# DLRM tower: one more embedding feature looked up by matmul in the first pair of chunks, one less gathered

**Profile.** The page is one execution under the profiler, slowest core; times in us unless marked ns, Lnnn a source line. Parts: engine busy times, 40 slices in busy tenths (PEclk is TensorE's granted clock), DMA queues, the critical chain, the costliest instruction groups (busy, mean ns, idle before and its releaser), DMA issues.

```text
span 363.7 us, 8224 instructions
## 1 busy us (share of the span) xinstructions
PE 337.2 (93%) x3376; PEld 287.7 (79%) x3376; DVE 202.7 (56%) x477; ACT 202.7 (56%) x265; POOL 247.4 (68%) x246
## 2 busy tenths in 40 slices
PE   0797999792999999999999999999999999999996
PEld 0676787681988888898898888887898888889885
DVE  0885997661406887336436787434444888155111
ACT  3286688672473566664473556674473565775111
POOL 5877877777777777777777777777777777730000
PEclk9998999998899999999999999999999999999999
DMA  6999384354254325236226433225227521214410
GB/s 155 249 254 241 104 248 126 100 131 121 61 136 133 86 52 137 66 81 167 60 71 177 111 100 86 66 72 156 77 61 162 140 65 44 55 39 119 109 41 1
DMA packets 46181, 40.55 MB, mean 111 GB/s; under 512 B 29067, under 2 KB 40323, under 8 KB 46145
## 3 DMA queue, kind: packets, MB, share of 16 engines
q1 hardware_dynamic: 38465, 24.29, 26.1%
q0 software_dynamic: 7680, 15.74, 17.1%
HBM read 34.25 MB, written 5.76 MB: 110 GB/s over the span
## 4 chain that ended last, share of the span: by engine, by line
PE 71%; POOL 20%; issue 6%; DMA 2%; ACT 0%; DVE 0%; POOLq 0%; DVEq 0%
PE oh_ps L517 31%; POOL rows L349 20%; PE mlp_ps L553 14%; PE dot_ps L535 12%; PE mlp_ps L562 8%; PE tr_ps L501 6%; DMA rows<-tbl_dram,idx_sb 2%; DMA idx_sb<-idx_dram 0%; ACT feat L372 0%; DVE h L461 0%; DVE h L458 0%; POOLq L344 0%; DVEq L99 0%
## 5 line engine op out<-in xcount | busy, mean ns | idle before, releaser
L349 POOL DMA_INDIRECT rows<-tbl_dram,idx_sb x240 | 246.9, 1029 | 74.5 <-issue 71.6
L442 DVE TENSOR_SCALAR onehot<-ids_bc 125x512 fp32r<-125x512 int16 x352 | 139.6, 448 | 39.5 <-PE oh_ps L517 23.6
L517 PE MATMUL oh_ps<-onehot,table_hi 125*128 125x512 f32 x352 | 114.4, 407 | 11.2 <-DVE onehot L442 11.1
L517 PE MATMUL oh_ps<-onehot,table_lo 125*128 125x512 f32 x352 | 110.6, 396 | 0.0
L372 ACT ACTIVATE feat<-tr_ps 128x512 f32<-128x512 f32 x60 | 74.2, 1236 | 31.8 <-PE tr_ps L501 31.2
L379 ACT ACTIVATE feat<-oh_ps 128x512 f32<-128x512 f32 x44 | 53.3, 1212 | 64.0 <-PE oh_ps L517 62.8
L517 PEld LDWEIGHTS oh_ps<-onehot,table_hi 125*128 125x128 f32 x352 | 65.0, 193 | 23.4 <-issue 11.8
L517 PEld LDWEIGHTS oh_ps<-onehot,table_lo 125*128 125x128 f32 x352 | 67.5, 192 | 14.8
L535 PE MATMUL dot_ps<-feat 128*54 128x52 f32 x2048 | 59.6, 217 | 3.9 <-issue 2.0
L535 PEld LDWEIGHTS dot_ps<-feat 128*54 128x54 f32 x2048 | 56.5, 133 | 8.4 <-issue 5.0
L451 DVE COPY dots<-dot_ps 54x416 f32<-54x416 f32 x56 | 33.3, 594 | 44.3 <-PE dot_ps L535 43.4
(11 more groups left out here) (24 smaller groups left out, 57.9 us busy)
## 6 DMA issues: line engine op xcount, KB each, us to landing
ids_bc<-ids_t_dram SPq DMA_DIRECT2D x44, 128.0 KB, 3.4
dots_scratch<-dots SPq DMA_DIRECT2D x28, 175.5 KB
rows<-tbl_dram,idx_sb POOLq DMA_INDIRECT x240, 2.8
dots<-tbl_dram SPq DMA_DIRECT2D x5, 480.0 KB
zt<-dots_scratch SPq DMA_DIRECT2D x14, 117.0 KB
w_sb<-tbl_dram SPq DMA_DIRECT2D x3, 480.0 KB
dense_sb<-dense_f_dram SPq DMA_DIRECT2D x8, 128.0 KB, 2.5
zt<-tbl_dram SPq DMA_DIRECT2D x2, 480.0 KB
```

Source lines behind the costliest of these rows:

```text
L349: nc.gpsimd.indirect_dma_start(rows[:, i % RING, k, t, :], None, tables[f], bass.IndirectOffsetOnAxis(ap=idx_sb[:, j % 2, x:x + 1], axis=0 ...
L442: last = nc.vector.tensor_scalar(onehot_part(m, part)[:, c, :], ids_bc[0:TP, m % IDSLOTS, :], float(part * PROWS + c), None, ALU.is_equal)
L517: last = nc.tensor.matmul(oh_ps[:, m % 2, :], table[0:TP, u, row * D:(row + 1) * D], onehot_part(m, part)[:, c, :], start=(table is table_ ...
```

**Timings so far.**

| | us |
|---|---|
| median of 3 runs | 365.35 (362.77 to 365.98) |
| the profiled execution | 365.67 |
| its span | 363.7 |
| PE busy | 337.2 (93%) |
| POOL busy | 247.4 (68%), idle before gathers 74.5, of it issue 71.6 |
| DVE busy | 202.7 (56%) |
| ACT busy | 202.7 (56%) |
| PE waits for the first one-hot matrices | 11.1 |
| PE waits for gathered rows | 8.4 |

**Reference program.**

```python
B, F, D = 2048, 26, 128          # 26 tables of 128 columns, 1000 to 125000 rows each
e = jnp.stack([tbl_0[ids[:, 0]], ..., tbl_25[ids[:, 25]]], axis=1)
sd = jnp.einsum('bfd,bd->bf', e, r_dense_features)
ss = jnp.einsum('bfd,bgd->bfg', e, e)
z = jnp.concatenate([r_dense_features, sd, ss[:, iu, ju]], axis=1)   # iu, ju: pairs above the diagonal
h = jnp.concatenate([z, r_dense_features], axis=1)
h = jnp.maximum(h @ W_top1 + b_top1, 0.0)    # 607 x 512
h = jnp.maximum(h @ W_top2 + b_top2, 0.0)    # 512 x 256
y = h @ W_top3                               # 256 x 1
```

**Modification.** In the first pair twelve features are looked up and fourteen gathered; the other three pairs keep eleven and fifteen. The feature that changes sides is the one of the ALONE unit, which the first pair therefore skips: 56 gathers in place of 60, and 14 units in place of 15. A twelfth table is read, split and held (table_hi, table_lo). To make room, zt is one buffer in place of two, and a chunk's z is loaded after the first layer of the chunk before it is done (the z of the last two chunks lies in a free half of the feature tile); the ring has six units in place of eight; and the raw tables have eight places, so that table 8 waits for table 0's place. The list FIRST has one more "l" step and no "r7", and its transposes start one lookup later. The first loads of pair 1's ids and of the dense features of chunk 1 stand ahead of the weights.

```diff
-NO = 11
-ONEHOT = [f for f in range(F) if ROWS[f] == SMALL][:NO]
+LOOKUPS = (12, 11, 11, 11)
+NO = min(LOOKUPS)
+ONEHOT = [f for f in range(F) if ROWS[f] == SMALL][:max(LOOKUPS)]
 GATHERED = [f for f in range(F) if f not in ONEHOT]
...
-ODD = GATHERED[-1]
-RING = 8
+ODD = ONEHOT[NO]
+RING = 6
...
+RAWS = 8
...
-FIRST = ("i0 s0 i1 s1 l0 c0 i2 s2 r0 l1 c1 i3 s3 r1 l2 c2 i4 s4 r2 l3 c3 i5 s5 r3 l4 c4 s6 i6 r4 l5 c5 s7 i7 "
-         "l6 c6 s8 i8 r5 l7 c7 s9 i9 r6 l8 c8 s10 i10 r7 f l9 c9 r8 j0 l10 c10 e0 e1 e2 e3 r9 j1 e4 e5 g j2 e6 e7 "
-         "r10 j3 j4 r11 j5")
+FIRST = ("i0 s0 i1 s1 l0 c0 i2 s2 l1 c1 i3 s3 r0 l2 c2 i4 s4 r1 l3 c3 i5 s5 r2 l4 c4 s6 i6 r3 l5 c5 s7 i7 r4 "
+         "l6 c6 s8 i8 r5 l7 c7 s9 i9 r6 f l8 c8 s10 i10 l9 c9 s11 i11 r8 l10 c10 r9 j0 l11 c11 e0 e1 e2 e3 r10 j1 "
+         "e4 e5 g j2 e6 e7 r11 j3 j4 j5")
...
+def looked(j):
+    return sum(LOOKUPS[:j])
+def unit_no(j, u):
+    return UNITS * j - (j > 0) + u - (j == 0 and u > ALONE)
...
-        table_hi = sb("table_hi", [P, NO, RPP * D], fp32r)
-        table_lo = sb("table_lo", [P, NO, RPP * D], fp32r)
+        table_hi = sb("table_hi", [P, NO + 1, RPP * D], fp32r)
+        table_lo = sb("table_lo", [P, NO + 1, RPP * D], fp32r)
...
-        zt = sb("zt", [P, 2, ZC + 1, CH], fp32)
+        zt = sb("zt", [P, ZC + 1, CH], fp32)
...
         def z_of(n):
 
+            if n >= NCH - 2:
+                z = n - (NCH - 2)
+                return spare(z * (ZC + 1) * CH, (z + 1) * (ZC + 1) * CH).rearrange("p (c b) -> p c b", b=CH)
+            return zt[:]
+
+        def dots_of(n):
+
             if n == NCH - 1:
-                return spare(0, (ZC + 1) * CH).rearrange("p (c b) -> p c b", b=CH)
-            return zt[:, n % 2]
-
-        def dots_of(n):
-
-            if n == NCH - 1:
-                return spare((ZC + 1) * CH, (ZC + 1) * CH + PACK * NJ * QS)
+                return spare(2 * (ZC + 1) * CH, 2 * (ZC + 1) * CH + PACK * NJ * QS)
             return dots[:]
...
         def raw_table(u):
-            if u < 3 or u >= 9:
-                return dots[:, u % 9 * RPP * D:(u % 9 + 1) * RPP * D]
-            if u in (3, 8):
-                return zt[:, u // 8].rearrange("p c b -> p (c b)")
-            if u == 4:
+            slot = u % RAWS
+            if slot < 3:
+                return dots[:, slot * RPP * D:(slot + 1) * RPP * D]
+            if slot == 3:
+                return zt[:].rearrange("p c b -> p (c b)")
+            if slot == 4:
                 return h1[:].rearrange("p c b -> p (c b)")
-            if u == 7:
+            if slot == 7:
                 return w2_sb[:].rearrange("p c n -> p (c n)")
-            return w1_sb[:, 2 * (u - 5):2 * (u - 4), :].rearrange("p c n -> p (c n)")
+            return w1_sb[:, 2 * (slot - 5):2 * (slot - 4), :].rearrange("p c n -> p (c n)")
...
             def load_table(u):
-                if u >= 9:
-                    sp.wait_ge(lo_made, u - 8)
+                if u >= RAWS:
+                    sp.wait_ge(lo_made, u - RAWS + 1)
...
             def make_z(n):
-                if 1 < n < NCH - 1:
-                    sp.wait_ge(l1_done, N1 // P * (n - 1))
+                if 0 < n < NCH - 2:
+                    sp.wait_ge(l1_done, N1 // P * n)
...
             load_idx(0)
-            load_ids(0)
-            load_table(0)
-            load_ids(1)
-            load_table(1)
-            for u in range(2, IDSLOTS):
+            for u in range(IDSLOTS):
                 load_ids(u)
                 load_table(u)
-            load_table(6)
-            load_table(7)
+            for u in range(IDSLOTS, RAWS):
+                load_table(u)
             load_dense(0)
             load_idx(1)
-            for u in range(8, NO):
+            for u in range(RAWS, NO + 1):
                 load_table(u)
-            for u in range(IDSLOTS, NO):
+                load_ids(u - RAWS + IDSLOTS)
+            for u in range(NO + 1 - RAWS + IDSLOTS, NO + 1):
                 load_ids(u)
-            sp.wait_ge(lo_made, 8)
+            load_dense(1)
+            for u in range(3):
+                load_ids(looked(1) + u)
+            sp.wait_ge(lo_made, RAWS)
...
                     for u in range(NO - 2, NO):
-                        load_ids(NO * j + u)
-                load_dense(n + 1)
+                        load_ids(looked(j) + u)
+                    load_dense(n + 1)
                 if j < NPAIR - 1:
-                    for u in range(IDSLOTS):
-                        load_ids(NO * (j + 1) + u)
+                    for u in range(0 if j else 3, IDSLOTS):
+                        load_ids(looked(j + 1) + u)
...
-            for i in range(NPAIR * UNITS):
-                j, u = divmod(i, UNITS)
+            for j, u in itertools.product(range(NPAIR), range(UNITS)):
+                if j == 0 and u == ALONE:
+                    continue
+                i = unit_no(j, u)
...
             def dot_products(n, v):
                 if v == 0:
-                    pe.wait_ge(transposed_out, UNITS * ((n + 1) // 2) + (ALONE + 1) * ((n + 1) % 2))
-                    pe.wait_ge(looked_up_out, NO * (n // 2 + 1))
+                    pe.wait_ge(transposed_out, unit_no(n // 2, UNITS if n % 2 else ALONE + (n > 0)))
+                    pe.wait_ge(looked_up_out, looked(n // 2 + 1))
```

More of the change, by code:

```diff
@@ L4 @@
 from contextlib import ExitStack
+import itertools
 B, F, D = 2048, 26, 128
@@ L154, in dlrm_tower @@
         dense_loaded = sem("dense_loaded")
-        table_loaded = [sem(f"table_loaded{u}") for u in range(NO)]
+        table_loaded = [sem(f"table_loaded{u}") for u in range(NO + 1)]
         dense_out = sem("dense_out")
@@ L188, in feat_view, with unit_view @@
             return v[:, fs[0] + 1:fs[-1] + 2:max(fs[-1] - fs[0], 1)]
-        def unit_view(i):
-            u = i % UNITS
+        def unit_view(u):
             if u == ALONE:
@@ L229, in load_idx @@
                 if j >= 2:
-                    sp.wait_ge(transposed, (j - 1) * UNITS)
+                    sp.wait_ge(transposed, unit_no(j - 1, 0))
                 sp.dma_start(idx_sb[:, j % 2, :], idx[j]).then_inc(idx_loaded[j % 2], DMA)
@@ L236, in load_ids @@
                     sp.wait_ge(onehot_made, PARTS * (m - IDSLOTS + 1))
-                src = ids_t[m // NO, m % NO:m % NO + 1, :]
-                sp.dma_start(ids_bc[:, m % IDSLOTS, :], src.broadcast_to([P, BOTH])
+                sp.dma_start(ids_bc[:, m % IDSLOTS, :], ids_t[m:m + 1, :].broadcast_to([P, BOTH])
                              ).then_inc(ids_loaded[m % IDSLOTS], DMA)
@@ L368, in dense_to_feat, with transposed_to_feat, looked_up_to_feat @@
                 nc.scalar.activation(feat_view(n % 2, [-1])[:, 0], dense_sb[:], ACT.Copy).then_inc(dense_out, 1)
-            def transposed_to_feat(i):
+            def transposed_to_feat(j, u):
+                i = unit_no(j, u)
                 act.wait_ge(transposed, i + 1)
-                nc.scalar.activation(unit_view(i), tr_ps[:, i % 2], ACT.Copy).then_inc(transposed_out, 1)
-            def looked_up_to_feat(m):
+                nc.scalar.activation(unit_view(u), tr_ps[:, i % 2], ACT.Copy).then_inc(transposed_out, 1)
+            def looked_up_to_feat(j, u):
+                m = looked(j) + u
                 act.wait_ge(onehot_read, PARTS * (m + 1))
-                if m >= NO:
-                    act.wait_ge(dots_done, 2 * (m // NO) * GUNITS)
-                both = feat[:, :, :, ONEHOT[m % NO] + 1]
+                if j:
+                    act.wait_ge(dots_done, 2 * j * GUNITS)
+                both = feat[:, :, :, ONEHOT[u] + 1]
                 nc.scalar.activation(both, oh_ps[:, m % 2, :].rearrange("p (c b) -> p c b", c=2), ACT.Copy
@@ L402, in _ @@
                     if kind == "i":
-                        shift_ids(NO * j + x)
+                        shift_ids(looked(j) + x)
                     if kind == "j":
-                        shift_ids(NO * (j + 1) + x)
+                        shift_ids(looked(j + 1) + x)
                     if kind == "s":
@@ L408, in _ @@
                     if kind == "c":
-                        looked_up_to_feat(NO * j + x)
+                        looked_up_to_feat(j, x)
                     if kind == "r":
-                        transposed_to_feat(UNITS * j + x)
+                        transposed_to_feat(j, x)
                     if kind == "q":
-                        transposed_to_feat(UNITS * (j - 1) + x)
+                        transposed_to_feat(j - 1, x)
                     if kind == "f":
@@ L463, in layer3 @@
                                                    ).then_inc(y_made, 1)
-            for u in range(NO):
+            for u in range(NO + 1):
                 split_lo(u)
@@ L474, in _ @@
                     for i in range(PLACES, 2 * PARTS + PLACES):
-                        make_part(NO * j + i // PARTS, i % PARTS)
+                        make_part(looked(j) + i // PARTS, i % PARTS)
                     dots_to_sbuf(n - 1)
@@ L478, in _ @@
```

(28 more changed lines are left out.)

**Effect.** New time over old: 0.9896, so faster.

| | before | after |
|---|---|---|
| median, us | 365.04 (362.77 to 366.50, 16 runs) | 360.97 (358.36 to 362.98, 16 runs) |
| the profiled execution, us | 365.67 | 359.05 |
| its span, us | 363.7 | 357.1 |
| PE busy, us | 337.2 | 335.2 |
| POOL busy, us | 247.4 | 241.8 |

The ratio is 0.9896, with a 95% interval of 0.9879 to 0.9913: 4.1 us faster by the medians. The two profiled executions lie 6.6 us apart, more than the medians, because the one after is among its fast ones. So the trace shows where time went; the size of it is taken from the medians.

The account below looks back on a forecast made before the run. PE sets the time nearly everywhere, but the first pair ends on POOL's gathers. Near 2 us there, most of 1.4 us in the products and perhaps 0.5 us later, together about 4 us: 361.4 us, range 358.8 to 364.6.

Parts of the forecast that it names:

- The waits at the end of the pair: End of first pair: PE's waits for rows, 0.71 and 4.58 us, go; last rows land at least 3.8 us earlier.
- The added lookup: First pair: one more lookup for PE and DVE brings PE to the pair's end about 4.0 us later.
- The wait for ACT's copy ahead of the products of chunk 1: Between the first pair's last transposes and the products of chunk 1: the wait, 1.27 us, stays.
- The late weights: Twelfth table and weights behind the dense load delay lookups or products' first copies 8 us more: 369.5 us, chance 0.07.
- The clock: Products of chunk 1, behind the idle stretch: 8.61 us against 7.18 in pair 2; most of 1.4 us comes back.
- The room: One z buffer and the smaller ring cost nothing: earlier layer done before next z is needed, POOL few units ahead.
- The later wait of 0.5 us: Behind the first pair: POOL stays ahead and removes a short wait later, perhaps 0.5 us.
- longer transposes: End of the first pair: transposes shrink to about 0.5 us each when PE has not been idle.

**Why the prediction was right, and which terms were off.**

The prediction was 361.4 us and the median came out at 360.97. The main cause of the gain is the one it named: before, the first pair of chunks ended on POOL's gathers, with PE idle for 0.71 and 4.58 us ahead of its last transposes, and the change takes four of the sixty gathers away. Two comparisons show it best; in both, on both sides, the weights are loaded ahead of the dense features of chunk 1, as in the kernel before. With the feature moved and the old order of PE's list kept the time was 360.50 us, 4.5 less than the kernel before on the same chip, and PE waited for no rows at the end of the pair. With the new order the ratio to the kernel before was 0.9841 (359.47 us) with the feature moved and 1.0006 (365.20 us) without, and without the move PE still waited 4.39 us there.

Two runs that undo the move point the same way, less cleanly. With the kernel after left as it is, but the four gathers done all the same into a tile that nobody reads from, the time was 364.63 us, 3.7 of the 4.1 us back. With the feature returned to the gathers and all else as after it was 363.87, not clear of the kernel before. In both, PE's longest wait for rows (3.68 and 4.29 us) came in the middle of the pair, for rows that landed 6.82 and 6.49 us after their gather started, while the late weights were loading; the median gather of the kernel before landed in 2.8 us.

- The waits at the end of the pair. It said that the two waits of PE for rows, 0.71 and 4.58 us, go, since the rows land at least 3.8 us earlier. Right, and too careful: the last gather of the pair starts at 78.68 us in place of 85.55, 6.9 us earlier, as the gaps between gathers go as well and this execution's gathers ran a little quicker. It had also taken the gather at 84.31 us for the last; that was the last but one.
- The added lookup. It said PE comes to the end of the pair 4.0 us later. This term was far too large: PE came to its last transposes at 83.13 us, and at 82.73 before (83.44 less 0.71 of idle), 0.4 us later. The products of chunk 0 begin at 65.05 us behind twelve lookups, and began at 64.91 behind eleven. Two things paid for the lookup. The new order of the list removed waits of 0.65 and 1.96 us for rows near 26 and 33 us. And the granted clock from 26 to 42 us was 1.00 in place of 0.89. With the old order kept and the weights early the lookup cost 2.6 us.
- The wait for ACT's copy ahead of the products of chunk 1. It said that this stays. It grew from 1.27 to 1.84 us.
- The late weights. It named them, with 8 us, as the way in which the time could end slower, and left them out of the sum. They do delay the first copies: DVE waits 3.28 us, PE 1.77 us. With the weights put back ahead of the dense load the time fell to 359.47 us, so by the medians they cost about 1.5 us. In the old order of the list the same loads came later again and the time was 365.24 us, against 360.50 with the weights early, 4.7 us. So of the 4.3 us that the order seemed to be worth (365.24 against 360.97) most was the weights: the order on its own, in the kernel before, gave 365.20 us, nothing.
- The clock. It expected most of 1.4 us back in the products of chunk 1. They took 8.61 us at a granted clock of 0.50 in their first microseconds, which is the 1.2 GHz level, and take 7.18 us at 1.00. With the new order alone PE sat idle for 4.39 us there, and the products took 8.45 us. The Trainium skill, "TensorE: Matmul & The Clock Gate", Part 1, says that the array drops to half its clock when it has been idle; the trace agrees, 0.50 behind 4.58 us of idle.
- The room. It said one z buffer and the smaller ring cost nothing. No cost is shown: the kernel before with these alone took 364.39 us, ratio 1.0003 (0.9979 to 1.0028).
- The later wait of 0.5 us. In the two traces PE's waits for rows behind the first pair fell from 0.5 to 0.2 us, and the time from the end of those products to the end of the span is the same to 0.1 us.

So the path was right, and the total came out right partly by luck. Up to the products of chunk 1 the prediction had 2 us of gain: 5.3 us of waits and 0.8 us of longer transposes less, 4.0 us of lookup more. The traces have 5.0 there: 5.3 and 0.7 less, 0.4 more for the lookup and 0.6 more for ACT's copy. With 1.4 us of clock and 0.1 behind the pair that is the 6.6 us between the two profiled executions, where the prediction's own sum was about 4. The medians of 16 runs lie 4.1 us apart. One trace shows why the two can differ. With the room alone made, all sixty gathers kept, an execution of 362.21 us had its last gather of the pair at 82.61 us in place of 85.55; PE waited 1.60 us at the end of the pair, and the products took 7.18 us. There neither the 4.58 us nor the 1.4 us of the clock was to be won. The prediction took both from one execution, of 365.67 us, as if they came in each; the lookup, priced 3.6 us too high, offset that in the sum.

What stays open: which terms are smaller in the executions at the median, since the kernel after was traced only in one of 359.05 us; what the other order of the loads of ids and dense features does by itself, which comes along in all comparisons of the move with early weights; what the four gathers cost when they are put back with the weights early; and whether the new order is worth anything once the weights are early. 359.47 us with it and 360.50 without have overlapping intervals.

The best version here is the kernel after with the weights loaded ahead of the dense features: 359.47 us, ratio 0.9841 (0.9811 to 0.9871).

**What to carry to other kernels.**

Where two engines meet again and again, shortening the one that is ahead moves its wait to the next meeting: the new order alone took away 2.6 us of early waits and gave nothing, and the move of one feature off the engine that was behind gave 4.5 us. After a change of this kind, look for a new wait on the engine that the change did not mean to touch: here a queue that works in order held the weights behind a load that had to wait for a copy, and putting them back ahead was worth another 1.5 us by the medians. A loss in one undoing run can belong to a second cause; undoing the order looked like all of the gain until the weights were early in both, and undoing the move made rows land in the midst of those weights. And terms read from one execution may not be there in the next: look at a second trace before they go into a sum.

**What the runs showed of the hardware.**

Two pauses of PE of about the same size did not have the same effect on its clock. With the new order alone PE paused 2.71 us ahead of the second 64 products of chunk 0, and these took 1.81 us, at a granted clock of 1.00 from 60 to 72 us; with the feature returned to the gathers and all else as after it paused 2.52 us at the same place, and they took 3.17 us. In the kernel before, waits of 0.65 and 1.96 us between 26 and 33 us left a granted clock of 0.89 from 26 to 42 us. With the feature moved, the old order and the weights early, waits of 1.06, 1.01 and 1.82 us between 26 and 38 us left it at 1.00 in the same window. What made the difference is not shown. So a clock loss such as the 1.4 us here is not to be counted on, either way, from one trace.

The rows of a gather take longer to land while a large load runs. In the kernel before, the gathers issued from 48 to 64 us, as the weights came in, took 5.9 us from issue to landing by the median, and those from 64 to 90 us 2.9 us.

A ring of four units of gathered rows in place of six did not hold POOL up: no wait for a place was longer than 0.3 us (three of them, against one with six).
